# First group of a graph layer's convolution: layer-norm rows of eight entering batches moved from ScalarE to GpSimd

### Which function is being tuned?

```python
h = jnp.maximum((x - mean(x)) / sqrt(var(x) + 1e-5), 0)      # over the 256 features
xc = transpose(h)                                            # batch, feature, node
c = relu(bn1(conv1d(xc, conv1_w)))                           # width 1
c = bn2(conv1d(c, conv2_w, pad=8))                           # 17 taps
x_conv = transpose(relu(c + xc))
# then: A = exp(-dist(h)) * adj, x_nmp = A @ relu(h @ w_msg.T + b_msg),
# a GRU cell on (x_conv, x_nmp, h), and x + its result
```

### What does the change do?

For j from 8 to 15 GpSimd, not ScalarE, scales and shifts the four 128x256 rows of a batch in place. ScalarE's row operation was a Relu with scale and bias; GpSimd's does the multiplication and the addition, and a fifth operation over the whole 128x1024 tile then takes the maximum with zero. It waits until the four have finished (a new semaphore `shifted`), and it alone reports the four rows to TensorE. Other batches are treated as before.

```diff
-        minus_ready, rest_left = sem("minus_ready"), sem("rest_left")
+        minus_ready, rest_left, shifted = sem("minus_ready"), sem("rest_left"), sem("shifted")
@@ pool_rows
             pool.wait_ge(ln_ready, j + 1)
             for i in range(NB):
-                nc.gpsimd.tensor_scalar(x_of(j)[:, i, :], x_of(j)[:, i, :], ln[j % 2][:, 0, i:i + 1], ln[j % 2][:, 1, i:i + 1],
-                                        ALU.mult, ALU.add).then_inc(hrow_ready, 1)
+                row = x_of(j)[:, i, :]
+                ins = nc.gpsimd.tensor_scalar(row, row, ln[j % 2][:, 0, i:i + 1], ln[j % 2][:, 1, i:i + 1], ALU.mult, ALU.add)
+                if j < G:
+                    ins.then_inc(hrow_ready, 1)
+                else:
+                    ins.then_inc(shifted, 1)
+            if j >= G:
+                pool.wait_ge(shifted, NB * (j - G + 1))
+                nc.gpsimd.tensor_scalar(x_of(j)[:, :, :], x_of(j)[:, :, :], 0.0, None, ALU.max).then_inc(hrow_ready, NB)
@@ the list of GpSimd
             for leaf in range(NALL):
                 g, p = divmod(leaf, NLEAF)
+                for j in stats(g, p):
+                    if in_bank(j):
+                        pool_rows(pool, j)
@@ the list of ScalarE
                 for j in stats(g, p):
-                    act_rows(act, j)
+                    if not in_bank(j):
+                        act_rows(act, j)
```

### What does the profiler show before the change?

One profiled execution on the slowest core, in us unless ns is written; L12 is line 12 of the kernel. 1 busy time (PEld: TensorE's weight loads), 2 busy tenths in 40 slices (PEclk: granted clock), 3 DMA queues, 4 the chain that ended last, 5 costly groups with the idle time before them and its releaser, 6 DMA issues.

```text
span 1930.6 us, 27261 instructions
## 1 busy us (share of the span) xinstructions
PE 1860.1 (96%) x8996; PEld 911.4 (47%) x8996; DVE 1570.7 (81%) x2096; ACT 1043.8 (54%) x1425; POOL 288.0 (15%) x251
## 2 busy tenths in 40 slices
PE   4899899999999999979999999999999999999997
PEld 2334444444444444535454545545454545545453
DVE  7799987787878679858888888888888888888884
ACT  5746864474447512555555555555555555555552
POOL 3100000000000000012212131222222132221212
PEclk9899999999999999999999999999999999999999
DMA  6333336443644373464363544536354453536341
GB/s 241 102 106 140 135 125 207 152 134 112 223 136 140 124 220 102 117 180 93 66 120 76 101 94 81 114 71 123 66 111 85 91 104 76 120 67 118 76 87 22
DMA packets 264634, 224.85 MB, mean 116 GB/s; under 512 B 142213, under 2 KB 224922, under 8 KB 264314
## 3 DMA queue, kind: packets, MB, share of 16 engines
q1 hardware_dynamic: 249258, 194.26, 41.1%
q10 hardware_dynamic: 14848, 29.36, 4.2%
q0 software_dynamic: 464, 0.40, 0.2%
HBM read 157.39 MB, written 66.59 MB: 116 GB/s over the span
## 4 chain that ended last, share of the span: by engine, by line
PE 55%; DVE 1%; ACT 0%; POOL 0%; issue 0%; POOLq 0%; DVEq 0%; ACTq 0%
PE pg L1855 38%; PE px L1906 9%; PE pu L1883 4%; PE pu L1873 2%; PE pu L1896 2%; POOL al L1524 0%; DVE ex L1759 0%; ACT ex L1607 0%; DVE mg L1747 0%; ACT ah L1612 0%; POOLq L1360 0%; ACT L1607 0%; DVE mg L1744 0%; ACT lin_right L1594 0%; ACT sf L1591 0%
## 5 line engine op out<-in xcount | busy, mean ns | idle before, releaser
L574 PE MATMUL kpair<-chs,wring 128*128 128x512 f16 x1984 | 605.6, 382 | 14.0 <-DVE cls L494 7.9
L574 PE MATMUL kpair<-cls,wring 128*128 128x512 f16 x992 | 378.6, 382 | 0.0
L574 PEld LDWEIGHTS kpair<-chs,wring 128*128 128x128 f16 x1984 | 193.4, 97 | 252.6 <-issue 16.0
L1524 POOL TENSOR_TENSOR al<-ex,ah 128x512 f16<-128x512 f32 x128 | 163.9, 1281 | 696.8 <-ACT ah L1612 696.8
L1855 PE MATMUL pg<-nh,y_room 128*128 128x512 f16 x768 | 259.8, 379 | 0.1
L1855 PE MATMUL pg<-ch,y_room 128*128 128x512 f16 x768 | 259.8, 379 | 0.0
L488 ACT ACTIVATE chs<-work_room 128x1048 f16<-128x1048 f32 (+1 forms) x104 | 112.1, 1078 | 252.7 <-PE kpair L574 207.4
L1759 DVE SCALAR_TENSOR_TENSOR ex<-ex,mask_t 128x512 f32<-128x512 f32 x128 | 137.9, 1077 | 48.1 <-ACT ex L1607 43.9
L1612 ACT ACTIVATE ah<-ex 128x512 f16<-128x512 f32 x128 | 80.5, 629 | 173.0 <-DVE ex L1759 173.0
L574 PEld LDWEIGHTS kpair<-cls,wring 128*128 128x128 f16 x992 | 96.9, 98 | 115.8 <-issue 4.3
L1855 PE MATMUL pg<-cl,y_room 128*128 128x512 f16 x384 | 145.5, 379 | 0.0
(11 more groups left out here) (281 smaller groups left out, 3228.0 us busy)
## 6 DMA issues: line engine op xcount, KB each, us to landing
wring<-tap_scratch SPq DMA_DIRECT2D x57, 512.0 KB, 3.6
wring<-tap_scratch SPq DMA_DIRECT2D x24, 768.0 KB, 4.4
conv_scratch<-y_room ACTq DMA_DIRECT2D x8, 2048.0 KB, 11.6
spare<-h_scratch SPq DMA_DIRECT2D x32, 512.0 KB, 5.5
spare<-in_adj SPq DMA_DIRECT2D x64, 256.0 KB, 6.5
out_t<-in_x SPq DMA_DIRECT2D x128, 128.0 KB, 3.0
xc_t<-conv_scratch SPq DMA_DIRECT2D x32, 512.0 KB, 9.4
adj_t<-in_adj SPq DMA_DIRECT2D x64, 256.0 KB, 7.4
```

The source lines that it names most:

```text
L574: last = nc.tensor.matmul(kp[(2 * leaf + ob) % KRING][:, :, :], w[:, t, k, ob * P:(ob + 1) * P], x[:, :, k, t * QB:(t + E) * QB], start=(i ...
L1524: nc.gpsimd.tensor_tensor(al[m % 2][:, :], ex[m % 2][:, :], ah[m % 2][:, :], ALU.subtract)\
```

### What were the times without the change?

| what | value |
|---|---|
| time, median of 3 runs | 1932.91 us (1931.18 to 1933.56) |
| profiled execution, its own time | 1932.42 us |
| its span | 1930.6 us |
| TensorE matmuls (PE) busy | 1860.1 us (96%) |
| VectorE (DVE) busy | 1570.7 us (81%) |
| ScalarE (ACT) busy | 1043.8 us (54%) |
| GpSimd (POOL) busy | 288.0 us (15%) |
| mean granted TensorE clock | 0.989 of full speed |

### What happened to the run time?

Run time stayed within half a per cent, up by 0.38%.

The changed kernel took 1941.24 us (median of 6 runs, 1939.14 to 1942.60), beside 1932.66 us for the kernel before (6 runs on the same chip): ratio 1.0038, 95% interval 1.0028 to 1.0048, 0.38% slower, 7.3 us (5.4 to 9.3). The profiled execution took 1942.30 us, near the top of its runs; its span is 1940.5 us.

A forecast was written before the change was run, and what follows sets the result against it. The prediction took TensorE to set the pace in the first group, VectorE almost level. It summed 10 us of VectorE's delay minus 5 us of ScalarE's relief to plus 5 us: 1938 us, range 1927 to 1949.

The forecast's parts named there:

- TensorE sets the pace with VectorE close behind: First of four groups: TensorE sets the pace, VectorE almost level; from 200 to 250 us idle 5.2 and 4.5 us.
- ScalarE's relief: Four row operations per batch, 2.05 us, leave ScalarE; clears most of TensorE's idle 200 to 250 us: minus 4 to 5 us.
- the transposes can wait for GpSimd: Eight batches of the first group: GpSimd's added 4.3 us a batch, 34 us in all, can be waited for by transposes.
- VectorE was to lose 20 us: After the normalisation's factors GpSimd holds VectorE up 2 to 3 us a batch; some 10 us of 20 reach TensorE.
- The way to the other side: VectorE's queue keeps the upper hand, GpSimd's passes fall into its gaps, only ScalarE's relief remains: 1928 us; chance of faster 0.28.

### Why the sum came out near and its terms did not

The main cause is the fifth step, GpSimd's pass over 128x1024 that takes the maximum with zero. With all eight batches on GpSimd but without that pass the kernel took 1934.06 us beside 1934.18 for the kernel before (ratio 1.0004, 0.9994 to 1.0013); with it the ratio is 1.0038 (1.0028 to 1.0048). So 0.34%, 6.6 us, go with the pass. It acts in two ways. It holds VectorE: five GpSimd passes a batch that nobody reads cost 0.25% (0.14 to 0.36), and four of them, without the long one, 0.01%, which leaves 0.24%, 4.6 us, for the long pass while nothing waits for it. And TensorE waits for it, 7.6 us before two batches' transposes, some of it in place of a later wait. How the 6.6 us divide between the two is not settled closer than the intervals, about 3 us either way; and the passes that nobody reads ran with ScalarE's rows still in its queue, so the two shares need not add up.

The forecast was 1938 us, 5 us slower; measured were 1941.24 us beside 1932.66, 7.3 us by the ratio (5.4 to 9.3). That the sum came near was luck: its terms were off to both sides. Point by point:

- That TensorE sets the pace with VectorE close behind held. From 200 to 250 us VectorE is busy for 48.7 of 50 us in the changed kernel.
- ScalarE's relief was to give 4 to 5 us, most of the idle time of TensorE from 200 to 250 us. With the eight batches' rows taken from ScalarE and done by nobody it gives 2.9 us (1.2 to 4.6). The forecast read TensorE's wait behind ScalarE's copy as ScalarE's queue being too long. But in that run two subtractions still waited 1.8 and 2.5 us there, and ScalarE stood 15.2 us for VectorE's differences where it was 8.7 us before. The trace of the kernel before had it already: shortly ahead of the copy that TensorE waited for until 208.39 us ScalarE stood 3.02 and 2.22 us for VectorE, and the rows that the forecast names there start at 210.25 us, after that wait. Once GpSimd does the rows, nothing measurable is left of the relief (1.0004 without the fifth step).
- That the transposes can wait for GpSimd is the step that failed. It priced a batch at 4.3 us (its terms, 2.24 and 2.0 us, make 4.2), as if GpSimd ran alone. GpSimd's busy time grew by 10.2 us a batch. The pass alone takes more than estimated, 2.77 us at its shortest and not 2.0. The rest came beside VectorE's operations with two inputs in SBUF: rows of 0.56 us took up to 4.7 us and the pass up to 4.67 us. TensorE waited 4.20 and 3.44 us before two batches' transposes. The forecast saw GpSimd only as the one that delays and not as the one that is delayed.
- VectorE was to lose 20 us, of which 10 would reach TensorE. It lost 8.4 us. With passes that nobody reads it lost 8.3 us, and 4.8 us (2.7 to 7.0) reached the end. With the four rows alone on GpSimd it lost 3.6 us, and nothing measurable reached the end. So the term was about twice too large. The wait for GpSimd, put at nothing, made up for that, and so did the relief of 5 us that did not show.
- The way to the other side, that VectorE's queue keeps the upper hand and only the relief is left, at 1928 us, was the better picture of the two engines. For the four rows without the pass it is what the time shows, 1934.06 us beside 1934.18, but without the relief.

In the profiles the first group's leaves took 6.4 us longer, and TensorE's waits in them grew by 5.7 us, from 9.8 to 15.5 us. TensorE's granted clock has a part in it too. Over the four stretches from 100 to 300 us it averages 0.965 (0.93, 1.00, 0.96, 0.97), and before 0.975 (0.93, 1.00, 0.97, 1.00): TensorE ran a little longer at 1.2 and not at 2.4 GHz. From these shares that is worth about 2 us (0.01 of 200 us), an estimate; from 250 to 300 us TensorE had no gap and still got 0.97, right after a wait of 2.74 us that ended at 248.52 us. (Before, the like wait ended at 240.23 us, in the stretch with 0.97.) No run took the clock by itself, and it differs in the other runs as well: 0.955 with the passes that nobody reads, 0.983 with the first two batches alone on GpSimd. So a longer wait in a trace need not be lost time of the same length.

Open: relief (minus 0.15%) and the four rows (plus 0.01%) measured singly do not quite add up to both together (plus 0.04%): 0.18% lie between, which the intervals, some 0.1% each, nearly cover. Not tested either is the same maximum in four short passes: whether the long pass costs by its length, by the amount of work that it adds, or by the moment at which it runs.

### What carries over to other kernels?

Work moved to an idle GpSimd is not priced by its length alone: next to a VectorE that runs two-input operations almost without a gap, its time from start to end was here twice its own work (81.4 us for about 40), and whoever waits for the last pass waits for that. Price both directions, what it delays and what delays it. Here the four 128x256 rows cost nothing that could be measured, and the slowdown came with one 128x1024 pass a batch; that shorter passes would have avoided it was not tested. And a wait that ends with ScalarE's copy need not be cured by emptying ScalarE's queue: look at what ScalarE itself waited for.

### What did the runs show of the hardware?

A waiting GpSimd operation did not come next after one VectorE operation. The first row of the third batch, in the kernel after (by source line, 157.3 to 160 us: ns, min/median/max):

```profile
L348 POOL TENSOR_SCALAR side<-side,ln x1: 3645/3645/3645, 157.3 to 157.3; 128x256 f32<-128x256 f32 x1
```

It is a row that takes 556 ns alone. It lasted across three VectorE operations in a row, a difference, a rest and a tap sum, all with two inputs in SBUF, which took 1.26, 1.25 and 1.22 us, as long as in the kernel before (1.26, 1.25 and 1.22 us). Over the eight batches GpSimd's time roughly doubled: about 40 us of work (eight times 2.24 and 2.77 us) took 81.4 us. VectorE lost 8.4 us.

Nor did the two take strict turns. VectorE's two differences over 128x2112 (4.74 us in the kernel before) and GpSimd's pass over 128x1024 (2.77 us at its shortest) together need 7.51 us one after the other; in the kernel after both began and ended between 119.91 and 125.67 us, in 5.76 us.

The Trainium skill, "SBUF — State Buffer", section "Who interferes with whom", says that a VectorE instruction with two SBUF inputs contends with a GpSimd instruction that reads SBUF. That the two contend, this trace shows (3645 against 556 ns). The section "SBUF: two separate sides" of the same page says that whichever of the two starts first has the shared ports for its whole instruction, while the other blocks. That is not what this trace shows: GpSimd waited out three instructions, the pass and the two differences overlapped by 1.75 us of work, and VectorE lost 8.4 us in all beside 81.4 us of GpSimd's passes.

GpSimd's pass over 128x1024 with one operation, a maximum with a constant, took 2.77 us at its shortest, more than four 128x256 rows with two operations each (2.24 us); with its output in fp16, and one row of 256 read over and over, it took 2.76 us as well.
